# Attention scores on 32x32 pieces, a folded Wq Wk^T, and later staging on GpSimd

### What does this kernel compute?

```python
# _L0_xattn_ref: 16 heads of 32; 257 context rows per batch
q, k, v = heads(query @ Wq), heads(key @ Wk), heads(value @ Wv)
attn = softmax(einsum('bhld,bhsd->bhls', q * SCALE, k))
x = einsum('bhls,bhsd->bhld', attn, v).transpose(0, 2, 1, 3).reshape(B, L, C) @ Wo + bo

# _L0_attn_ref: one head of 512, causal, softmax over the whole 32x32 matrix
q, k, v = x @ Wq + bq, x @ Wk + bk, x @ Wv + bv
scores = where(causal, einsum('btd,bsd->bts', q, k) / scale, NEG_INF)
e = exp(scores - scores.max((-2, -1)));  w = e / e.sum((-2, -1))
return einsum('bts,bsd->btd', w, v)

# _L0_ffn_ref: 512 -> 2048 -> 512 with binarized weights, exact gelu

x = x + xattn(layernorm(x), ctx_1024, ctx_1024)   # ctx_1024: 128 x 257 x 512
x = x + attn(layernorm(x))
x = x + ffn(layernorm(x))
```

### Which lines change?

Cross attention: the queries of a batch are copied as they are (`qb_hi`, `qb_lo`, two copies in place of eight), and each head's score is a matmul of its own of 32 rows by 32 columns of the array, 48 in place of 12 a batch. Group and head change places in the order of the scores, so probabilities, outputs, the rows of the last token and the rows of Wo follow that order. The waits for the scores stand ahead of the last matmul of the values before them. Token stages: M = Wq Wk^T is computed once in the kernel, with the terms that the biases bring (`shift_col`, `row_w`, `const_col`); a group's scores are then (x2 M + shift) x2^T plus a term for each row, in place of two projections. GpSimd's staging for the next group gets a wait for the low half of x2T.

```diff
@@ cross_attention, gpsimd
-                for h in range(HPG):
-                    rows = slice(32 * h, 32 * h + 32)
-                    nc.gpsimd.tensor_copy(bd_hi[rows, :, h, :],
-                                          heads_hi[rows, :, bass.ds(b * L, L)]).then_inc(bd_ready, 1)
-                    nc.gpsimd.tensor_copy(bd_lo[rows, :, h, :],
-                                          heads_lo[rows, :, bass.ds(b * L, L)]).then_inc(bd_ready, 1)
+                for qb, heads in ((qb_hi, heads_hi), (qb_lo, heads_lo)):
+                    nc.gpsimd.tensor_copy(qb[:, :, :], heads[:, :, bass.ds(b * L, L)]).then_inc(qb_ready, 1)
@@ cross_attention, tensor
-            def score(i, u):
+                for n, (a, w) in enumerate(steps):
+                    if scores_next and n == len(steps) - 1:
+                        await_scores(*scores_next)
+                    mm = nc.tensor.matmul(v_bank(t), a, w, start=(n == 0), stop=(n == len(steps) - 1))
+                mm.then_inc(v_ps, 1)
...
-                for g in range(KC):
-                    mm = run(psum[:, g, 0:S + 1],
-                             [(q[:, g, :, :].rearrange("p h l -> p (h l)"), k[u // 2][:, g, u % 2, 0:S + 1])
-                              for q, k in passes(bd_hi, bd_lo, kT_hi, kT_lo)])
+
+            def score(i, u):
+                for n, (q, k) in enumerate(passes(qb_hi, qb_lo, kT_hi, kT_lo)):
+                    for turn in range(KC):
+                        for h in range(HPG):
+                            g = (h + turn) % KC
+                            rows, outs = slice(32 * h, 32 * h + 32), slice(32 * g, 32 * g + 32)
+                            mm = nc.tensor.matmul(psum[outs, h, 0:S + 1], q[rows, g, :],
+                                                  k[u // 2][rows, g, u % 2, 0:S + 1], start=(n == 0),
+                                                  stop=(n == 2))
                 mm.then_inc(s_ps, 1)
...
-                    mm = run(out_bank[:, g, :], [(p[:, g * ST + t, :], v[:, t, cols]) for t in range(ST)
-                                                 for p, v in passes(pT_hi, pT_lo, v_hi[u % 2], v_lo[u % 2])])
+                    mm = run(out_bank[:, h, :],
+                             [(p[:, h * ST + t, :],
+                               v[:, t, :].rearrange("p (g h d) -> p h g d", g=KC, h=HPG)[:, h])
+                              for t in range(ST)
+                              for p, v in passes(pT_hi, pT_lo, v_hi[u % 2], v_lo[u % 2])])
@@ token_stages, gpsimd
                 if not (isinstance(n, int) and n == NG - 1):
+                    pool.wait_ge(s["x2T_lo_done"], T * (n + 1))
                     stage_heads(n + 1)
                     stage_input(n + 1)
@@ token_stages, vector
+            def row_terms(n):
+
+                for t in range(T):
+                    dve.wait_ge(s["norm2_done"], T * n + t + 1)
+                    past(dve, s["row_term_done"], T * n + t)
+                    nc.vector.tensor_tensor_reduce(
+                        out=val[:, :], in0=xn[:, t, :], in1=row_w[:, :], op0=ALU.mult, op1=ALU.add,
+                        scale=1.0, scalar=0.0, accum_out=row_term[:, t:t + 1]).then_inc(s["row_term_done"], 1)
+                dve.wait_ge(s["row_term_done"], T * (n + 1))
+                nc.vector.tensor_tensor(mask_row[:, :, :], row_term[:, :].unsqueeze(2).to_broadcast([P, T, BT]),
+                                        mask[:, :].unsqueeze(1).to_broadcast([P, T, BT]),
+                                        ALU.add).then_inc(s["mask_row_done"], 1)
...
                 F(2, 3, 4)
                 if front:
                     low_T(s["x2T_hi_done"], x2T_hi, x2T_lo, s["x2T_lo_done"], n)
+                    if isinstance(n, int) and n == 0:
+                        fold_products()
+                    row_terms(n)
@@ token_stages, tensor
+            def turn(w):
+
+                for c in range(KC):
+                    if w == 2:
+                        pe.wait_ge(s["turn_lo_done"], c + 1)
+                    for k in range(KC):
+                        cols = slice(k * P, (k + 1) * P)
+                        mm = run(turn_bank(c)[:, cols], [(part[:, w, k, c * P:(c + 1) * P], ident_h[:, :])
+                                                         for part in (late_hi, late_lo)])
+                    mm.then_inc(s["turn_ps"], 1)
+
+            def fold_weights():
+
+                pe.wait_ge(s["turn_lo_done"], 2 * KC)
+                for m in range(KC):
+                    cols = slice(m * P, (m + 1) * P)
+                    mm = run(turn_bank(m), [(q[:, 1, e, cols], k[:, 2, e, :]) for e in range(KC)
+                                            for q, k in passes(late_hi, late_lo, late_hi, late_lo)])
+                mm.then_inc(s["fold_ps"], 1)
+                pe.wait_ge(s["bias_rep_done"], 2)
+                run(g_bank(0), [(b[:, e, :], q[:, 1, e, :]) for e in range(KC)
+                                for b, q in passes(bk_rep_hi, bk_rep_lo, late_hi, late_lo)])
...
                 F(5)
                 if front:
                     pe.wait_ge(s["x2T_lo_done"], T * (n + 1))
-                    for r in range(4):
-                        hi, lo = late["sWq" if r < 2 else "sWk"]
+                    if isinstance(n, int) and n == 0:
+                        pe.wait_ge(s["fold_lo_done"], KC)
+                    for r in range(2):
+                        hi, lo = late["sM"]
                         for c in range(2):
-                            m = 2 * (r % 2) + c
+                            m = 2 * r + c
...
                 F(6, 7)
                 if front:
-                    pe.wait_ge(s["qk_lo_done"], 4 * (n + 1))
+                    pe.wait_ge(s["qk_lo_done"], 2 * (n + 1))
                     for t in range(T):
                         rows = slice(t * P, (t + 1) * P)
-                        mm = run(sc_bank[:, t, :], [(q[:, m, rows], k[:, KC + m, rows]) for m in range(KC)
-                                                    for q, k in passes(qk_hi, qk_lo, qk_hi, qk_lo)])
+                        mm = run(sc_bank[:, t, :], [(q[:, m, rows], k[:, m, rows]) for m in range(KC)
+                                                    for q, k in passes(qk_hi, qk_lo, x2T_hi, x2T_lo)])
```

More of the change, by code:

```diff
@@ L350, in last_tokens @@
                 act.wait_ge(v_last_ps, 1)
-                nc.scalar.mul(vl[:, :].rearrange("p (h g d) -> p g h d", h=4, g=KC),
-                              v_last_bank.rearrange("p (g h d) -> p g h d", h=4, g=KC),
-                              W_UNSCALE).then_inc(vl_done, 1)
+                nc.scalar.mul(vl[:, :], v_last_bank, W_UNSCALE).then_inc(vl_done, 1)
             high_weight(0)
@@ L443, in cross_attention @@
         v_lo = [sb_in(ctx, f"v_lo{u}", [P, ST, D], F16) for u in range(2)]
-        bd_hi = sb_in(ctx, "bd_hi", [P, KC, HPG, L], F16)
-        bd_lo = sb_in(ctx, "bd_lo", [P, KC, HPG, L], F16)
+        qb_hi = sb_in(ctx, "qb_hi", [P, KC, L], F16)
+        qb_lo = sb_in(ctx, "qb_lo", [P, KC, L], F16)
         e = sb_in(ctx, "e", [P, KC, S + 1])
@@ L465, in cross_attention @@
         late_lo_done = sem_in(ctx, "late_lo_done")
-        names = ["bd_clear", "bd_ready", "k_col", "last_done", "k_ps", "v_ps",
+        names = ["qb_ready", "k_col", "last_done", "k_ps", "v_ps",
                  "s_ps", "pv_ps", "k_hi_done", "k_lo_done", "v_hi_done", "v_lo_done", "max_done",
@@ L469, in cross_attention @@
                  "o_norm_done", "o_T_done", "o_hi_done", "o_lo_done"]
-        (bd_clear, bd_ready, k_col, last_done, k_ps, v_ps, s_ps, pv_ps,
+        (qb_ready, k_col, last_done, k_ps, v_ps, s_ps, pv_ps,
          k_hi_done, k_lo_done, v_hi_done, v_lo_done, max_done, neg_done, e_done, e_hi_done, e_lo_done, pT_landed,
@@ L494, in load_last, with load_output_weight @@
                 past(sp, last_done, b - 1)
-                for h in range(HPG):
-                    sp.dma_start(v_rep[u % 2][h * L:(h + 1) * L, :, :].rearrange("p g d -> p (g d)"),
-                                 v_last_rows[bass.ds(b, 1), h * P:(h + 1) * P].to_broadcast([L, P])
+                for g in range(KC):
+                    sp.dma_start(v_rep[u % 2][g * L:(g + 1) * L, :, :].rearrange("p h d -> p (h d)"),
+                                 v_last_rows[bass.ds(b, 1), g * P:(g + 1) * P].to_broadcast([L, P])
                                  ).then_inc(rep_landed[u % 2], 16)
+            def load_output_weight():
+                by_slot = late_w[0:1].rearrange("o (h d) (g n) -> g d (o h) n", h=HPG, g=KC)
+                for g in range(KC):
+                    sp.dma_start(late_raw[32 * g:32 * g + 32, 0, :].rearrange("p (h n) -> p h n", h=HPG),
+                                 by_slot[g]).then_inc(late_landed, 16)
             def load_late(n):
                 past(sp, late_lo_done, KC * n)
-                sp.dma_start(late_raw[:, :, :], late_w[bass.ds(n, 1)].rearrange("o p n -> p o n")
-                             ).then_inc(late_landed, 16)
```

(157 more changed lines are left out.)

### What does the profiler show before the change?

How to read it: one execution, slowest core, us unless ns; L and a number is a source line. 1 busy time by engine, 2 the same in 40 slices (tenths; PEclk the granted TensorE clock), 3 DMA queues, 4 the chain that set the end, 5 groups by cost and what they waited for, 6 DMA issues and landing times. The chain is left out here.

```text
span 2810.2 us, 51774 instructions
## 1 busy us (share of the span) xinstructions
PE 2685.3 (96%) x17468; PEld 1589.4 (57%) x17468; DVE 1712.2 (61%) x3492; ACT 1275.9 (45%) x2826; POOL 773.4 (28%) x1530
## 2 busy tenths in 40 slices
PE   7999999999999999999999999668999998999999
PEld 4455555555555555555555555345666666666666
DVE  7566656555565555655556555476566666566664
ACT  4355554454544544445444454234344443444344
POOL 2233433333333333333333333112111111111110
PEclk9999999999999999999999999879999999999999
DMA  3243433333333333333333333330000000000000
GB/s 139 96 96 95 104 86 87 88 79 89 86 86 88 79 88 86 85 89 79 88 87 85 90 79 80 74 107 21 16 16 16 15 30 15 15 15 15 20 19 16
DMA packets 336307, 185.75 MB, mean 66 GB/s; under 512 B 282352, under 2 KB 302832, under 8 KB 335728
## 3 DMA queue, kind: packets, MB, share of 16 engines
q1 hardware_dynamic: 336240, 184.90, 25.8%
HBM read 109.06 MB, written 8.65 MB: 42 GB/s over the span
## 5 line engine op out<-in xcount | busy, mean ns | idle before, releaser
L680 DVE TENSOR_TENSOR e_lo<-e,e_hi 128x1024 f16<-128x1024 f32 x128 | 156.8, 1225 | 414.3 <-ACT e_hi L610 414.3
L597 ACT ACTIVATE v_hi<-psum 128x512 f16<-128x512 f32 x256 | 152.8, 597 | 529.8 <-PE psum L764 529.8
L764 PE MATMUL psum<-c_hi,xWk_hi 128*128 128x512 f16 x1024 | 388.1, 379 | 2.3 <-PEq L136 2.3
L764 PE MATMUL psum<-xWv_hi,c_hi 128*128 128x512 f16 x1024 | 388.1, 379 | 0.0
L764 PE MATMUL psum<-xWv_lo,c_hi 128*128 128x512 f16 x1024 | 388.1, 379 | 0.0
L764 PE MATMUL psum<-xWv_hi,c_lo 128*128 128x512 f16 x1024 | 388.1, 379 | 0.0
L764 PE MATMUL psum<-c_lo,xWk_hi 128*128 128x512 f16 x1024 | 388.1, 379 | 0.0
L764 PE MATMUL psum<-c_hi,xWk_lo 128*128 128x512 f16 x1024 | 388.1, 379 | 0.0
L604 ACT ACTIVATE e<-psum,neg_max 128x257 f32<-128x257 f32 x512 | 236.3, 474 | 281.0 <-DVE neg_max L662 281.0
L673 DVE SCALAR_TENSOR_TENSOR v_lo<-psum,v_hi 128x512 f16<-128x512 f32 x256 | 177.1, 692 | 222.0 <-ACT v_hi L597 221.7
L118 POOL TENSOR_TENSOR c_lo<-ctx_raw,c_hi 128x1024 f16<-128x1024 f32 x128 | 271.9, 2124 | 12.9 <-ACT c_hi L347 10.3
(11 more groups left out here) (193 smaller groups left out, 5890.2 us busy)
## 6 DMA issues: line engine op xcount, KB each, us to landing
ctx_raw<-in_ctx_main SPq DMA_DIRECT2D x128, 512.0 KB, 3.3
xs<-in_x SPq DMA_DIRECT2D x8, 1024.0 KB, 5.6
v_rep<-v_last_rows SPq DMA_DIRECT2D x512, 16.0 KB, 1.8
xb<-in_x SPq DMA_DIRECT2D x16, 512.0 KB, 3.6
out<-res_out SPq DMA_DIRECT2D x32, 256.0 KB, 2.0
ffn_raw<-in_w_t SPq DMA_DIRECT2D x11, 512.0 KB, 3.6
late_raw<-in_late_w SPq DMA_DIRECT2D x4, 1024.0 KB, 4.8
res<-in_w_t SPq DMA_DIRECT2D x5, 512.0 KB, 4.1
```

The source lines that it names most:

```text
L597: nc.scalar.mul(v_hi[u][:, t, :], v_bank(t), W_UNSCALE).then_inc(v_hi_done, 1)
L680: nc.vector.tensor_tensor(e_lo[:, :, :], e[:, :, 0:S], e_hi[:, :, :], ALU.subtract).then_inc(e_lo_done, 1)
L764: mm = nc.tensor.matmul(bank, a, b, start=(n == 0), stop=(n == len(steps) - 1))
```

### How long did it take before?

| what | value |
|---|---|
| time, median of 3 | 2809.39 us (2808.72 to 2812.09) |
| profiled execution | 2811.9 us, span 2810.2 us |
| PE (TensorE matmul) busy | 2685.3 us, 96% |
| PEld (TensorE weight load) | 1589.4 us, 57% |
| DVE (VectorE) busy | 1712.2 us, 61% |
| ACT (ScalarE) busy | 1275.9 us, 45% |
| POOL (GpSimd) busy | 773.4 us, 28% |
| mean granted TensorE clock, share of full | 0.978 |

### What was predicted before the run?

The prediction took TensorE to bound both changed stages. Scores -40, fold -84, staging -25, row terms and shorter cover +10 and one-time work +25 summed to -114 us, so 2695 us, range 2630 to 2780.

### Did it help?

Faster: a run takes 7.5% less time than it did.

The changed kernel takes 2599.18 us (2597.76 to 2601.78) against 2809.86 us (the median of four executions of the kernel before), a ratio of 0.925 (95% interval 0.9234 to 0.9266): 211 us faster, where 114 us were forecast, and 31 us under the lower end of the range.

What follows compares the result with a forecast made beforehand.

Steps and rivals of the forecast that it cites:

- the staging: Token stages: moving GpSimd's staging behind x2T should free some 25 us of TensorE's 56.7 us of waits for gelu_lo.
- the scores: Cross attention: 48 pieces of 32x32 take 1.0 us a batch for 1.3, about -40 us.
- the fold: Token stages: half of a group's 96 projection matmuls go, 5.3 us a group, 84 us over 16.
- the 10 us to be given back: Token stages: row terms and shorter cover cost about 10 us of what is gained.
- the case that would have made the kernel slower: Cross attention: each small matmul with its load costs 0.055 us, +170 us, kernel about 2905 us; 0.10 for slower.
- the 5.3 foretold: Token stages: 48 fewer projection matmuls a group at 0.11 us each save 5.3 us a group.
- 25 as foretold: Added once: turning two matrices, the product and bias row, and evictions that nothing hides, about 25 us.

### Why was the prediction right in direction and 97 us short?

The forecast was 211 - 114 = 97 us short, mainly on two terms of its sum: the staging (54 us short) and the scores (35 us short). Of the fold, only the 10 us to be given back did not come.

**Staging: said 25 us, is 65 to 79.** This is the term that failed most. TensorE waited 56.7 us for gelu_lo, the low half of the feed-forward's gelu output that VectorE computes; the prediction let less than half of that go when GpSimd's staging moved later, gave no reason for the half that was to stay, and put what the clock does behind the wait at nothing. With the wait for x2T ahead of the staging as the only edit, the old kernel gained 78.9 us (2811.3 to 2732.4); with that wait alone taken out of the changed kernel, it lost 65 to 67. Two things were mis-sized:

- The wait goes nearly whole, 56.7 to 6.6 us, not 25 us of it. It had one cause in each of 14 groups. Before, GpSimd's add on xb (the next group's input) ran from 2379.07 for 2.50 us and ended at 2381.57; the gelu_lo that TensorE needed next started at 2379.30 and took 2.55 us where it takes 0.42, to 2381.85. The prediction set 3.22 us for three of them against 0.42 for one and split it no further; it was one held and two at full speed. After the change a gelu_lo starts beside the same add and ends at 2148.13, again 0.28 us after the add has ended, at 2147.85. The two normalisations end 0.28 and 0.27 us after the copies beside them (2378.20 and 2379.37, for 2377.92 and 2379.10). In these pairs VectorE isn't slowed in proportion, it is held until GpSimd's instruction is through. The Trainium skill, "SBUF — State Buffer", section "Who interferes with whom", says that a VectorE instruction with two inputs in SBUF contends with a GpSimd instruction that reads SBUF, through a shared port pair that is an exclusive lock. The trace agrees for gelu_lo, which has two such inputs: with only the add moved, it fell to its free length (1.08 us for three) and TensorE's waits to 26.6 us, while the two normalisations stayed at 2.42 us beside the copies, which had not moved. GpSimd gives way too: its copies, 1.03 and 1.23 us before, take 1.33 and 1.50 us after, where each starts while VectorE computes a row term.
- The prediction left out what follows the wait. After 3.58 us of idling, TensorE's granted clock fell (0.57 over the next stretch), and eight transposes took 1.71 us for 0.87. Filling the wait with 14 useless matmuls a group kept the clock at 1.00 and made the old kernel 25.3 us faster. The time from one group to the next fell by 5.58 us with the moved staging (59.39 to 53.81): 3.58 are the wait (50 us over 14 groups), and the other 2.0 are the clock, as the filler gave back 2.02 (59.39 to 57.37). 14 x 5.58 = 78 us. The clock's part varies: in the changed kernel with the staging in its old place, groups with the same 4.0 us of waits took 52.17 us at a clock of 1.00 and 54.78 us at 0.94.

**Scores: said 40 us, are 75.** That 32x32 pieces on different rows and columns of the array run side by side was right: a pass of 16 starts 0.12 and 0.19 us after the one before, where one full-size matmul of 257 columns takes 0.11. How far, no row of before told, and the prediction put 1.0 us a batch, with something for entering and leaving the pieces. The block of scores takes 0.73 us for 1.32, entering and leaving included, and 0.585 us x 128 = 75 us. The kernel with the new cross attention alone is 74.7 us faster. At 0.73 us for 48 the pieces cost about 0.015 us each, far from the 0.055 us of the case that would have made the kernel slower. The Trainium skill, "TensorE: Matmul & The Clock Gate", section "Part 3: Packing small matmuls — row/col tiling", reports 10.6 times for a packing of 16 pieces. Here 48 pieces would take 5.3 us one after another by an estimate of 0.11 us each, the pitch of a full-size matmul, and take 0.73 us, 7.2 times less, with their weight loads and the change of form in it; no run has the pieces one by one. The gain over the block-diagonal form is only 1.8 times, since that form already did four heads at a time.

**Fold: said 84 - 10 - 25 = 49 us, is 58** (2732.4 - 74.7 - 2599.2, the moved staging and the new cross attention taken off). Between the old kernel with the moved staging and the changed one, which differ in the token stages by the fold alone, the time from one group to the next falls from 53.81 to 48.57 us, 5.24 us for the 5.3 foretold. Nothing of it is given back by the row terms and the shorter cover, against the 10 us foretold. From TensorE's last matmul of cross attention to group 1's first residual add on VectorE it is 104.5 us (1732.8 to 1837.3) in the changed kernel against 84.3 (1806.9 to 1891.2) with the moved staging alone: computing the product once costs 20 us net, and 25 as foretold if group 0 saves its own 5.2 us in that stretch. 15 x 5.24 - 20 = 58 us.

The shares of fold and staging depend on their order. With the staging still in its old place the fold gave 70.8 us (2736.6 to 2665.8), as the clock then cost less behind the same wait (1.15 us a group for 2.0), and the staging moved after it gave 65 to 67; why the clock fell less with the fold is open.

So the measured 211 us come from three changes of like size, 75 us for the scores, 79 for the staging and 58 for the fold, when the staging is counted first. The largest is one line: it moves GpSimd's staging from a place where TensorE needs VectorE at once to one where it has 5 us of projections to do, and so takes away 50 us of waits and 28 us of lower clock.

### What carries over to other kernels?

When VectorE and GpSimd work side by side, look for the VectorE instruction that ends just after a GpSimd one does, at several times its usual length; then move the GpSimd work to where TensorE has enough to do that doesn't need VectorE. Price a wait of TensorE by its length and by what the clock does behind it: compare the same instructions behind the wait and elsewhere. A row of merged instructions (3.22 us for three) can hide one that was held, so split the row before pricing it.

### What was unexpected of the hardware?

Useless matmuls in a wait made a kernel faster: 14 of 512 columns in each of 15 groups, 25.3 us less, though one of these groups had no wait to fill. And the clock's loss isn't the same for equal waits: in the changed kernel with the staging in its old place it is none in one group (52.17 us at 1.00) and 2.6 us in another (54.78 us at 0.94), and none in the two groups looked at where only the add was moved and the longest wait was 1.4 us (clock 1.00). No run shows what decides between them.
